# Scales of 4-bit weights fetched by row with indirect DMAs instead of one-hot products, in a decoder layer

### Which function is being tuned?

```python
def _dequant(qweight, scales, qzeros, g_idx):
    shifts = jnp.arange(PACK, dtype=jnp.uint32) * BITS
    qw = qweight.astype(jnp.uint32)
    w = (qw[:, None, :] >> shifts[None, :, None] & MAXQ).reshape(-1, qweight.shape[1])
    qz = qzeros.astype(jnp.uint32)
    z = ((qz[:, :, None] >> shifts[None, None, :] & MAXQ) + 1).reshape(qzeros.shape[0], -1)
    s = scales[g_idx]
    return (w.astype(scales.dtype) - z[g_idx].astype(scales.dtype)) * s
...
x = _layernorm(x + attention(x));  x = _layernorm(x + xattn(x, ctx))
h = silu(x @ Wg) * (x @ Wu);       x = _layernorm(x + h @ Wd)
```

### What does the change do?

The scales of a unit are fetched from DRAM into SBUF by an indirect DMA that GpSimd issues, one row of scales for each partition: 8 loads of 128 x 1376 for gate and up into two buffers, 11 of up to 128 x 512 for down. The split, the one-hot product of the scales, the copy to `nib16` and the bank for the scales are gone; VectorE multiplies the unit's PSUM bank by the power and the fetched scales in one instruction. Units have two PSUM banks of their own; scores have one pair. `w_f32` has three buffers. The scales of down pass through a DRAM scratch once, by a DMA. The plan's constants and the order of the units differ, the first sequence's feed-forward steps are laid singly between the last steps of the second's attention, and the last token tile's down product is done in two halves of 256 columns.

```diff
-    return [("gu", (m, c, p)) for p in range(len(PIECES)) for m in (1, 0) for c in range(DC)] + \
+    return [("gu", (m, c, p)) for m in (1, 0) for c in range(DC) for p in range(len(PIECES))] + \
            [("down", j) for j in range(FC)]
...
-            ("scale_power", 2), ("split", 0), ("ln1_a", 0), ("wsum", 0), ("split", 1), ("ln1_b", 0), ("onehotT", (0, 4)),
-            ("xqT", 0), ("xqT", 1), ("ln1_stats", 1), ("wscale", 0), ("split", 2), ...
+            ("scale_power", 2), ("ln1_a", 0), ("wsum", 0), ("ln1_b", 0), ("onehotT", (0, 4)),
+            ("xqT", 0), ("xqT", 1), ("ln1_stats", 1), ("wscale", 0), ...
...
-MAX_LEAD = 7
+MAX_LEAD = 9
-GU_SLOTS = 22
+GU_SLOTS = 21
-FFN_EARLY = 7
+FFN_EARLY = 6
...
-        st_bank = stack.enter_context(nc.psum_tensor("st_bank", [P, 4, 512], F32))
+        st_bank = stack.enter_context(nc.psum_tensor("st_bank", [P, 2, 512], F32))
+        unit_bank = [stack.enter_context(nc.psum_tensor(f"unit_bank{a}", [P, 512], F32)) for a in range(2)]
...
# TensorE
-                if kind == "split" and i > 0:
-                    ...
-                        last = pe.matmul(scale_sum[0:96, n0:n0 + nn], power_diag[0:96, :], s_f32[0:96, n0:n0 + nn],
-                                         start=True, stop=False)
-                        for n in range(i):
-                            last = pe.matmul(scale_sum[0:96, n0:n0 + nn], take_off[0:32 * n + 32, n, :],
-                                             s_rows[0:32 * n + 32, n0:n0 + nn], start=False, stop=(n == i - 1))
...
-                    pe.matmul(st_bank[0:kk, 2 * a + 1, 0:nn], onehot[:, col, 0:kk], scales, start=True, stop=True).then_inc(scales_full, 1)
...
-                    a = pairs.fill(pe)
+                    if score_items[i] >= 1:
+                        pe.wait_ge(scores_free, score_items[i])
...
-                    if j % 4 == 0:
-                        pe.wait_ge(low_w, 2 * DC * (j // 4 + 1))
+                    if j == 0:
+                        pe.wait_ge(low_w, 2 * DC * len(PIECES))
...
+                if kind == "down_half":
+                    k = ring.fill(pe, bank_free)
+                    columns, tokens = slice(i * D // 2, (i + 1) * D // 2), slice((TPB - 1) * P, TPB * P)
+                    for j in range(FC):
+                        ...
# ScalarE
-                    act.activation(nib16[0:kk, n % 2, 0:nn], st_bank[0:kk, 2 * a, 0:nn], ACT.Copy).then_inc(centred_ready, 1)
...
# GpSimd
+            def fetch(r):
+                m, c = 1 - r // DC, r % DC
+                if r == 0:
+                    pool.wait_ge(w_ready, 1)
+                if r == 1:
+                    pool.wait_ge(w_ready, 2)
+                if r >= 2:
+                    wait_scaled(pool, len(PIECES) * (r - 1) - 1)
+                col = DC * m + c
+                pool.indirect_dma_start(scale_row[r % 2], None, sc_all,
+                                        bass.IndirectOffsetOnAxis(ap=fetch_row[:, col:col + 1], axis=0)).then_inc(in_scales[r], 16)
...
-                if kind == "pre" and units.index(i) >= 1:
-                    low_part(units.index(i) - 1)
+                if kind == "fetch":
+                    fetch(i)
+                if kind == "pre" and units.index(i) >= 2:
+                    k = units.index(i)
+                    low_part(k - 2)
+                    if k < (2 * DC - 1) * len(PIECES) and k % len(PIECES) == 0:
+                        fetch(k // len(PIECES) + 1)
+                    if 0 <= k - 2 * DC * len(PIECES) + FETCH_DOWN < FC:
+                        fetch_down(k - 2 * DC * len(PIECES) + FETCH_DOWN)
...
# VectorE
-                    dve.tensor_tensor(dst, nib16[0:kk, n % 2, 0:nn], st_bank[0:kk, 2 * a + 1, 0:nn],
-                                      ALU.mult).then_inc(pair_free[a], 1)
+                    dve.scalar_tensor_tensor(out=dst, in0=unit_bank[n % 2][0:kk, 0:nn], scalar=grown, in1=scales,
+                                             op0=ALU.mult, op1=ALU.mult).then_inc(unit_free, 1)
```

More of the change, by code:

```diff
@@ L35 @@
 EXP10 = 0x6400
+SCALE_AT = QKC * S
+FETCH_DOWN = 4
 NEG_PAIR = -0.007857322692871094
@@ L70 @@
 SLOTS = B * SETS * PAIRS
-MAX_LEAD = 7
-CTX_FIRST = 1
-CTX_REST_AT = 6
+MAX_LEAD = 9
+CTX_FIRST = 2
+CTX_REST_AT = 9
 BETWEEN_AT = 0
[L75 to L79, removed]
-GU_SLOTS = 22
-POST_AT = (17, 17, 17, 18, 18, 19, 19, 19, 20, 20, 21, 21, 22, 23, 24, 24, 25, 25, 25, 25)
-DOWN_FIRST = 5
+BETWEEN_STEP = 2
+RESTACK = 1
+WO_AT = 2
+UNPACK_UP = (9, 14)
+UNPACK_GATE = (0, 4)
+GU_SLOTS = 21
+POST_AT = (17, 17, 17, 18, 18, 19, 20, 20, 21, 22, 22, 22, 23, 24, 25, 25, 25, 25, 25, 25)
+DOWN_FIRST = 6
 FFN_FIRST = 11
-FFN_EARLY = 7
-FILL = (3, 1, 0, 3, 0, 2, 0, 1, 1, 1)
+FFN_EARLY = 6
+FILL_AT = (0, 0, 0, 0, 0, 0, 0, 3, 3, 4, 6, 7, 7, 8, 11, 11, 15, 17, 19, 19)
 DOWN_EARLY = 1
@@ L100, in make_plan @@
     plan = [("const", 0), ("index", 0), ("ints", 0), ("scale_power", 0), ("idents", 0), ("scale_power", 1), ("ln1_stats", 0),
-            ("scale_power", 2), ("split", 0), ("ln1_a", 0), ("wsum", 0), ("split", 1), ("ln1_b", 0), ("onehotT", (0, 4)),
-            ("xqT", 0), ("xqT", 1), ("ln1_stats", 1), ("wscale", 0), ("split", 2), ("wo_scale", 0), ("onehotT", (4, 19)), ("ln1_a", 1), ("ln1_b", 1),
+            ("scale_power", 2), ("ln1_a", 0), ("wsum", 0), ("ln1_b", 0), ("onehotT", (0, 4)),
+            ("xqT", 0), ("xqT", 1), ("ln1_stats", 1), ("wscale", 0), ("wo_scale", 0), ("onehotT", (4, 19)), ("ln1_a", 1), ("ln1_b", 1),
             ("clear", 0)] + ctx[:CTX_FIRST] + \
-           [("xqT", 2), ("xqT", 3), ("weights", 0), ("rowscale", 0), ("rowscale", 1)]
+           [("xqT", 2), ("xqT", 3), ("weights", 0), ("fetch", 0), ("rowscale", 0), ("rowscale", 1)]
     ctx = ctx[CTX_FIRST:]
@@ L153, in make_plan @@
         if n == WO_AT:
-            plan += [("wo", 0)]
+            plan += [("wo", 0), ("fetch", 1)]
         if n >= CTX_REST_AT:
@@ L185, in make_plan @@
         fill += [("down_mm", (0, u, c)) for c in range(3)] + [("down_out", (0, u))]
[L186 to L189, removed]
+    fill_at = FILL_AT[-len(fill):]
+    for n, step in enumerate(sum(post, [])):
+        plan += [step] + [x for at, x in zip(fill_at, fill) if at == n]
     plan += [("ffn", (1, j)) for j in range(FC)] + [("h_end", 1)]
-    for u in range(TPB):
-        plan += [("down_mm", (1, u, c)) for c in range(3)]
+    plan += [("down_mm", (1, 0, c)) for c in range(3)] + [("down_half", half) for half in range(2)]
     plan += [("down_out", (1, u)) for u in range(TPB)]
@@ L283, in decoder_layer @@
         gix = sb("gix", [P, 19], I32)
+        fetch_row = sb("fetch_row", [P, 19], I32)
         gixf = sb("gixf", [P, 3, 19], F32)
@@ L288, in decoder_layer @@
         stats = sb("stats", [P, TILES, 8], F32)
+        last_stats = sb("last_stats", [P, 12], F32)
         mv = sb("mv", [P, TILES, 4], F32)
@@ L362, in decoder_layer @@
         in_ctx, in_q, in_sc = [sem(f"in_ctx{b}") for b in range(B)], sem("in_q"), sem("in_sc")
-        in_zq, in_gu, in_gix = sem("in_zq"), sem("in_gu"), sem("in_gix")
+        in_zq, in_sd, in_gix = sem("in_zq"), sem("in_sd"), sem("in_gix")
+        in_scales = [sem(f"in_scales{r}") for r in range(2 * DC)]
+        in_down_scales = [sem(f"in_down_scales{j}") for j in range(FC)]
         in_qd, in_trig = sem("in_qd"), sem("in_trig")
@@ L366, in decoder_layer @@
         pool_step = sem("pool_step")
[L367 to L368 removed]
+        lanes_full = sem("lanes_full")
+        scores_full, scores_free, unit_free = sem("scores_full"), sem("scores_free"), sem("unit_free")
         bank_full, bank_free = sem("bank_full"), sem("bank_free")
@@ L422, in decoder_layer @@
             if kind in ("wscale", "rowscale", "qk", "ctx_sum", "max", "norm", "ffn") or \
-                    (kind == "scale_power" and i >= 1) or (kind == "down_mm" and i[0] > 0 and i[2] == 0):
+                    (kind == "scale_power" and i >= 1) or kind == "down_half" or (kind == "down_mm" and i[0] > 0 and i[2] == 0):
                 n += 1
@@ L426, in decoder_layer, with wait_scaled @@
                 n += 1
-        def wait_taken(eng, item):
-            eng.wait_ge(pair_free[item % 2], item // 2 + 1)
+        def wait_scaled(eng, n):
+            eng.wait_ge(unit_free, n + 1)
         def wait_exp(eng, n, part):
-            wait_taken(eng, st_items["st", (n, part)])
+            eng.wait_ge(scores_free, score_items[n, part] + 1)
         block = stack.enter_context(nc.Block())
@@ L467, in take @@
                 return (self.n - 1) % self.slots
[L469 to L504, removed]
         @block.sync
@@ L523, in _ @@
                 sp.dma_start(trig[j::SET, :, :].rearrange("d a t -> d (a t)"), cst[0:DH, P:P + 2 * S]).then_inc(in_trig, 16)
-            sp.wait_ge(s_summed, 2)
+            sp.wait_ge(in_sc, 16)
+            sp.dma_start(sd_scratch.rearrange("g (v i) -> g v i", v=8),
+                         s_f32[2 * GU:2 * GU + GD, 0:8 * P].rearrange("g (v i) -> g v i", v=8)[:, :, 0:D // 8]).then_inc(in_sd, 16)
```

(117 more changed lines are left out.)

61 lines of the change are left out of this document (16 added, 45 removed).

### What does the profiler show before the change?

The page is one execution under the profiler, slowest core; times in us unless marked ns, Lnnn a source line. Parts: engine busy times, 40 slices in busy tenths (PEclk is TensorE's granted clock), DMA queues, the critical chain, the costliest instruction groups (busy, mean ns, idle before and its releaser), DMA issues.

```text
span 294.5 us, 4216 instructions
## 1 busy us (share of the span) xinstructions
PE 227.8 (77%) x1393; PEld 126.4 (43%) x1393; DVE 194.9 (66%) x436; ACT 159.6 (54%) x261; POOL 102.7 (35%) x148
## 2 busy tenths in 40 slices
PE   0197578566898988959773879998689869999991
PEld 0022155333333333324221247755564437889540
DVE  4996979998997786786879363353647854332133
ACT  1278629975776867855795475666444131333100
POOL 3827893022245445413334131424322101222100
PEclk9999999955999999997998699999999978999999
DMA  7990342770063000000000000000000001000000
GB/s 221 382 394 7 123 176 73 155 132 2 3 132 47 2 1 0 1 4 0 1 1 0 3 0 2 0 3 1 0 3 0 36 0 38 0 3 2 0 36 37
DMA packets 7718, 14.90 MB, mean 51 GB/s; under 512 B 1680, under 2 KB 4656, under 8 KB 7184
## 3 DMA queue, kind: packets, MB, share of 16 engines
q1 hardware_dynamic: 7216, 14.40, 16.7%
q10 hardware_dynamic: 480, 0.23, 0.3%
HBM read 12.20 MB, written 2.36 MB: 49 GB/s over the span
## 4 chain that ended last, share of the span: by engine, by line
PE 48%; DVE 28%; ACT 11%; issue 8%; POOL 2%; DMA 2%; DVEq 0%; SPq 0%; ACTq 0%; POOLq 0%
PE dve_bank L797 18%; PE dve_bank L820 5%; PE pv_bank L737 4%; PE pv_bank L820 4%; DVE mrow L1312 4%; PE dve_bank L668 3%; DVE region_a L1327 3%; PE st_bank L723 2%; DVE stats L1115 2%; PE st_bank L636 2%; DMA w_gu<-sc_all 2%; DVE w_gu L1306 1%; PE st_bank L713 1%; DVE amax L1141 1%; ACT probs L959 1%
## 5 line engine op out<-in xcount | busy, mean ns | idle before, releaser
L797 PE MATMUL dve_bank<-tern,w_gu 128*128 128x256 f16 (+1 forms) x528 | 59.6, 274 | 2.6 <-DVEq L1406 2.6
L797 PEld LDWEIGHTS dve_bank<-tern,w_gu 128*128 128x128 f16 (+1 forms) x528 | 52.4, 101 | 11.0 <-DVEq L1406 3.3
L1312 DVE TENSOR_REDUCE mrow<-dve_bank 128x2 f32<-128x512 f32 x64 | 43.1, 686 | 12.0 <-PE dve_bank L668 10.7
L959 ACT ACTIVATE probs<-st_bank 128x1024 f32<-128x1024 f32 x32 | 32.7, 1022 | 15.1 <-PE st_bank L723 14.6
L1029 POOL TENSOR_TENSOR w_gu<-region_a,w_gu 128x512 f16<-128x512 f32 (+1 forms) x24 | 25.5, 1062 | 37.2 <-ACT w_gu L863 36.9
L668 PE MATMUL dve_bank<-qk_stack 128*128 128x256 f16 x128 | 27.5, 307 | 8.6 <-DVE mrow L1312 6.5
L1402 DVE SCALAR_TENSOR_TENSOR trig<-trig,dve_bank 128x256 f32<-128x256 f32 (+1 forms) x22 | 9.3, 421 | 32.8 <-ACT trig L1001 32.7
L1044 POOL TENSOR_TENSOR rstd<-mv,small 128x1 f32<-128x1 f32 x16 | 9.4, 585 | 54.0 <-DVE mv L1118 53.7
L1327 DVE TENSOR_TENSOR region_a<-nib,st_bank 128x512 f32<-128x512 bf16 (+2 forms) x35 | 22.5, 644 | 7.9 <-ACT nib L939 4.3
L1021 POOL TENSOR_TENSOR region_a<-trig,region_a 128x256 f16<-128x256 f32 (+1 forms) x22 | 15.0, 682 | 33.0 <-ACT region_a L854 32.6
L723 PE MATMUL st_bank<-qk_stack 128*128 128x512 f16 x64 | 20.5, 403 | 1.6 <-DVE region_a L1327 1.0
(11 more groups left out here) (182 smaller groups left out, 416.6 us busy)
## 6 DMA issues: line engine op xcount, KB each, us to landing
w_gu<-ctx SPq DMA_DIRECT2D x2, 1024.0 KB, 15.8
region_a<-wT SPq DMA_DIRECT2D x1, 1536.0 KB, 9.7
qk_stack<-qk_scratch SPq DMA_DIRECT2D x8, 192.0 KB, 5.5
state<-x SPq DMA_DIRECT2D x2, 512.0 KB, 8.2
region_a<-woT SPq DMA_DIRECT2D x1, 1024.0 KB, 12.6
qk_stack<-qk_scratch SPq DMA_DIRECT2D x16, 64.0 KB, 2.2
out<-state SPq DMA_DIRECT2D x4, 256.0 KB, 2.0
packed_down<-qd SPq DMA_DIRECT2D x1, 768.0 KB, 7.3
```

The source lines that it names most:

```text
L797: last = pe.matmul(dve_bank[k][0:w, m * S:(m + 1) * S], lhs, rhs[:, c, tokens], start=(c == 0 and n == 0), stop=(c == DC - 1 and n == 2))
L959: act.activation(probs[:, n % 2, part * 4 * S:(part + 1) * 4 * S], st_bank[:, 2 * a:2 * a + 2, :].rearrange("p a n -> p (a n)"), ACT.Exp). ...
L1312: dve.tensor_reduce(mrow[:, q, s % 2, 2 * pair:2 * pair + 2], dve_bank[k][:, :].rearrange("p (e k) -> p e k", e=2), AX.X, ALU.max).then_in ...
```

### How fast was the old version?

| what | value |
|---|---|
| median of 3 runs | 293.65 us (292.51 to 296.93) |
| the profiled execution's own time | 296.33 us |
| its span | 294.5 us |
| TensorE matmul busy | 227.8 us (77%), 1393 instructions |
| VectorE busy | 194.9 us (66%), 436 |
| ScalarE busy | 159.6 us (54%), 261 |
| GpSimd busy | 102.7 us (35%), 148 |

### Faster or slower?

The edit saved 4.9% of the run time.

The changed kernel takes 278.66 us (277.73 to 280.36, 4 runs) against 293.74 us (292.51 to 296.93, 4 runs); the ratio is 0.951, with a 95% interval of 0.944 to 0.957. The profiled execution took 278.43 us, with a span of 276.6 us against 294.5, so the two traces differ by 17.9 us, a little more than the medians (15.1 us). Some executions fall in a slower state; the ratios compare the others alone, and so a ratio is not always the quotient of the medians beside it.

A forecast was written before the change was run, and what follows sets the result against it. It took a chain of waits to bound the start, and handovers between nearly full engines the attention stage. 293.65 - 5 (start) - 6 (stage) = 282.65, say 283 us; 275 to 291 in 8 cases of 10.

The forecast's parts named there:

- The start: Start of the kernel: removing the split takes 9.95 us off the chain of waits; half is credited, 5 us.
- One reason given for the half: At the start, ScalarE's weight sums and VectorE's normalisation of the first rows become the chain, so only 5 us is credited.
- The stage: Attention stage: 35 ScalarE copies of 565 ns go, 19.8 us; 30% of that is credited, 6 us.
- the new order of the plan: The fitted order of the steps, counted as nothing in the forecast.
- VectorE becomes the limit: Attention stage: VectorE keeps its product and becomes the limit, so 6 of ScalarE's 19.8 us are credited.
- GpSimd has room for 19 loads: Attention stage: GpSimd gets 19 indirect loads but is busy only 9.24 of 20 us there.
- The rival, one pair of banks for the scores: Attention stage: score products can't run under the previous exponential, 26 us shows, about 300 us; slower by over 2%: 0.08.
- Halves at the end count as nothing: End of the kernel: the new last halves were counted as nothing.

### Why was the prediction right in direction and short in size?

The main cause of the 15 us lies in the stage of the exponentials: the change took work off ScalarE and TensorE there and gave the units banks of their own, and the plan was refitted to that, both together; some 5 us come from the split that is gone from the start. From the first to the last exponential the kernel before took 126.5 us. With the new work, banks and order of the units but the plan's constants of before it took 125.0, with the new plan but the work of before 125.5, with both 112.7. In whole times: 293.7 us before, 285.7 with the new work alone, 296.6 with the new plan alone (1.5% slower, 0.6 to 2.5), 278.7 with both. A difference of 1 to 1.5 us in the stage is no more than executions differ by: with only the split's later parts left out the kernel before had a stage of 125.4 us. Nor is it TensorE's clock: in the stage its mean granted value was 0.96 before and 0.93 after, and 0.92 in the two kernels between.

- *The start: half of the split's 9.95 us, 5 us.* Right in size, in part by luck. The 9.95 us count from the start of the split's first copy, and not from its end as the prediction says; the first copy went too, so the sum stands. The first projection product starts 5.5 us earlier, and the kernel before without the split's second and third part took 289.5 us, about 4.6 less (288.2 without its longest execution). One reason given for the half doesn't hold: ScalarE's weight sums do not become the chain; GpSimd's unpacking of the zeros and VectorE's normalisation do. The luck is about 1.5 of the 5.5 us: VectorE's copy of the ternary weights takes 0.64 us where it took 2.13. In the kernel before it started at 37.94 us, 0.03 us behind a memset of GpSimd that ran for 1.80 us; in the changed kernel no memset runs then. "SBUF — State Buffer" of the Trainium skill (section "Who interferes with whom") says that a copy of VectorE in a two-port mode and a GpSimd instruction lock each other out, the second to start waiting for the first. The trace agrees only roughly: the copy ended 0.36 us behind the memset, where alone it takes 0.64, and no run separates it.
- *The stage: 30% of ScalarE's 19.8 us of copies, 6 us.* This term was mis-sized: the stage is 13.8 us shorter. The step that failed is that the new order of the plan was counted as nothing. With the plan's constants put back the changed kernel takes 285.7 us, 7.1 more, and the stage is only 1.5 us shorter than before. So the freed time alone was worth less than the credit, and with the refit more than twice it. Each cost by itself in the new plan, uncertain by about 1 us: ScalarE's copy, made and waited for, 4.5 us; 35 more products on TensorE, 3.0 us. In the old plan the same copy costs 1.6 us, which is not clear of the noise.
- *VectorE becomes the limit.* Only in part. Between 60 and 140 us it is busy 72.9 of 80 us, where it was 66.0, and TensorE 63.2; its total hardly changed (194.9 and 194.0 us). But over the whole stage TensorE stays the busiest engine, with 93.5 of 112.7 us against VectorE's 87.8 (103.9 and 88.9 of 126.5 before), and products added to TensorE cost time. With the old plan VectorE is busy 67.8 of the 80 us, and TensorE's weight loads wait 14.5 us, between 60 and 200 us, for the row maxima that come back through GpSimd, 6.9 in the new plan. That the old plan loses its time at this wait is not shown: with only the places of the units, of the steps after the attention and of the feed-forward put back it is 5.8 us, and the kernel still takes 3.7 us more.
- *GpSimd has room for 19 loads.* Right: an issue takes about 1.05 us there, and VectorE waited 0.2 us in all for scales of the gate and up weights.
- *The rival, one pair of banks for the scores, 300 us.* It fell: ScalarE waited for scores 15.1 us in place of 14.6, 0.5 more, where the rival wanted 13.
- *Halves at the end count as nothing.* Nearly: from the first of the last sequence's down products to the end it is 20.0 us in place of 20.5.
- *Not foreseen:* the longer lead takes 3.1 of the start's 5.5 us back before the first exponential (with the old plan in the changed kernel it starts at 68.6 us in place of 72.2). That it is paid for within the stage is likely, not shown.

What no run shows by itself: the units' own banks, the third buffer of `w_f32` and the new order of the units. In the new plan, from 296.6 us with all the old work to 278.7, the split (4.6 to 5.9, measured in the old plan), copy and product (4.5 and 3.0) make some 12 to 13 of 18 us; about 5 are left for these three and for what the parts do together. The banks are the nearest candidate: in the kernel before TensorE and its weight loads waited 11.4 us in all, ahead of the products of the scales, until VectorE had freed the bank; in the changed kernel they wait 1.9 us for VectorE ahead of the products into the units' banks. More products on TensorE do not bring this wait back. Of the plan, the places of the later steps carry 3.7 us; the lead's part, about 2 us by two executions, is not settled.

### What carries over to other kernels?

Where no engine is full, work that is taken off some of them can show little until the order of the steps is fitted to it: here 1.5 us of the stage with the old order, 13.8 with the new. A refit belongs to the change, and is measured in four corners: old and new work with old and new order. With its second input in PSUM VectorE's product was never slowed beside GpSimd's subtractions, so a copy out of PSUM ahead of a product can cost more than the copy: here 4.5 us for the copy and another 6.2 for reading its result.

### What did the runs show of the hardware that was not expected?

With the copy to `nib16` put back and read, 25 of VectorE's 35 products of two SBUF operands (`nib16` and the fetched scales) took what they take with one operand in PSUM, within 0.02 us: 0.74 to 0.77 us for 512 columns, 0.57 to 0.58 for 352. The other ten took 0.83 to 1.67 us; nine of them started while a subtraction of GpSimd was running, and the tenth 0.13 us ahead of one. With one operand in PSUM no product took longer than 0.75 us, although GpSimd did the same subtractions. Two kernels that differ in this operand, and in that TensorE could refill the bank already after the copy, lie 6.2 us apart (289.4 and 283.2 us), the one with both operands in SBUF being slower. "SBUF — State Buffer" of the Trainium skill (section "Who interferes with whom") says that an instruction of VectorE with two SBUF inputs contends with a GpSimd instruction that reads SBUF, and that one with at most one, outside the two-port modes, does not; both halves agree here.

The indirect loads of 128 rows of 1376 scales landed 4.5 to 7.1 us (median 4.7) after their issue. Once the chain of waits of after passes through one, at 82.27 us (start us, duration us, work):

```profile
80.84 1.17 POOL w_gu L973
...
82.27 5.05 DMA region_a<-sc_all,fetch_row
87.34 0.75 DVE region_a L1306
```

GpSimd issued this load late, behind its own subtraction, and the product followed on its landing; VectorE itself had waited 0.2 us for it.
